# New instruction orders on TensorE, ScalarE, VectorE and GpSimd for a one-core gated-attention and FP4 feed-forward block

### Which function is being tuned?

```python
q, k, v = heads(Wq), heads(Wk), heads(Wv)
k = k / jnp.maximum(jnp.linalg.norm(k, axis=-1, keepdims=True), 1e-12)
gamma = jax.nn.sigmoid(Wg * k + bg)
lam = jax.nn.sigmoid(Wl * k + bl)
rho = (1.0 - lam) * gamma
def step(S, inp):
    q_t, k_t, v_t, r_t = inp
    S = rho_col * S + (1.0 - rho_col) * (v_t[..., None] * k_t[..., None, :])
    return S, jnp.einsum('bhv,bhvk->bhk', q_t, S)
x = _layernorm(x + scan(step) @ Wo.T)
def fp4_quant_dequant(x):              # blocks of 16 along the last dim
    scale = jnp.maximum(jnp.max(jnp.abs(xb), axis=-1, keepdims=True) / 6.0, 1e-12)
    idx = jnp.searchsorted(_MID, jnp.abs(xb / scale))
    return _GRID[idx] * jnp.sign(xb) * scale
h = silu(fp4_linear(x, w_gate)) * fp4_linear(x, w_up)        # 128 -> 352
x = _layernorm(x + fp4_linear(h, w_down))                    # 352 -> 128
```

### What does the change do?

Only the order of the calls in the four straight lists changes; every call, its operands and its semaphore waits stay. The new lists came from a plan whose rule for which VectorE and GpSimd instructions exclude each other was corrected, searched on the mean of four plans with scattered durations. Most of the moves lie in the attention and in its overlap with the first six pairs. VectorE's and ScalarE's lists change most; the pairs from 6 to 11 keep their order but for small swaps. GpSimd's list changes in seven places.

```diff
@@ TensorE @@
             k_proj(0, 0)
+            v_proj(0, 0)
             sum_squares(0, 0)
-            v_proj(0, 0)
             q_proj(0, 0)
             k_proj(1, 1)
             scores(0, 0, 1)
             sum_squares(1, 1)
+            v_proj(1, 1)
+            q_proj(1, 1)
+            k_proj(2, 0)
             scores(0, 0, 0)
-            q_proj(1, 1)
-            v_proj(1, 1)
-            k_proj(2, 0)
+            sum_squares(2, 0)
+            scores(1, 1, 1)
             scores(1, 1, 0)
-            scores(1, 1, 1)
-            sum_squares(2, 0)
-            v_proj(2, 0)
-            turn_u(0, 0)
             q_proj(2, 0)
             k_proj(3, 1)
+            turn_u(0, 0)
+            sum_squares(3, 1)
             y_sums(0, 0)
-            sum_squares(3, 1)
+            q_proj(3, 1)
             o_proj(0, 0)
-            q_proj(3, 1)
+            v_proj(2, 0)
...
@@ ScalarE @@
             log_decay(0, 0)
+            cross(0, 0, 1)
             log_ss(1, 1)
             root_k(1, 1)
-            cross(0, 0, 1)
+            copy_v(1, 1)
+            copy_q(1, 1)
+            exp_gam(1, 1)
+            exp_rho(0, 0)
+            square_k(2, 0)
+            exp_grow(0, 0)
+            exp_lam(1, 1)
             cross(0, 0, 0)
-            copy_q(1, 1)
-            exp_rho(0, 0)
-            copy_v(1, 1)
-            exp_lam(1, 1)
+            log_ss(2, 0)
             exp_anchor(0, 0)
-            square_k(2, 0)
+            root_k(2, 0)
+            log_decay(1, 1)
+            square_w()
             exp_fall(0, 0)
-            exp_grow(0, 0)
-            exp_gam(1, 1)
+            square_k(3, 1)
+            copy_q(2, 0)
+            copy_u(0, 0)
+            exp_gam(2, 0)
+            exp_lam(2, 0)
+            log_ss(3, 1)
+            log_decay(2, 0)
+            exp_rho(1, 1)
             cross(1, 1, 1)
-            log_ss(2, 0)
-            log_decay(1, 1)
-            root_k(2, 0)
-            square_w()
...
@@ VectorE @@
             max_w()
+            norm_k(0, 0)
             pad_w()
-            norm_k(0, 0)
             mask(0, 0, 1)
+            scan(0, 0)
+            mark(0, 0)
+            norm_k(1, 1)
             invert_w()
-            scan(0, 0)
+            middle(0, 0)
+            centre(0, 0)
+            tail(0, 0)
             mask(0, 0, 0)
-            norm_k(1, 1)
-            tail(0, 0)
+            write(0, 0)
+            gaps(0, 0)
             norm_w()
-            mark(0, 0)
-            middle(0, 0)
-            gaps(0, 0)
-            centre(0, 0)
-            write(0, 0)
+            norm_k(2, 0)
+            scan(1, 1)
+            middle(1, 1)
             mask(1, 1, 1)
-            scan(1, 1)
-            norm_k(2, 0)
             mask(1, 1, 0)
-            middle(1, 1)
             tail(1, 1)
+            mark(1, 1)
             centre(1, 1)
...
@@ GpSimd @@
             grow_u(3, 1)
             root_var(1, 1)
             sum_logs(5, 1)
+            quantise_w()
             grow_u(4, 0)
             root_var(2, 0)
-            quantise_w()
             sum_logs(6, 0)
+            root_var(3, 1)
             grow_u(5, 1)
-            root_var(3, 1)
             quantise_x(0, 0)
...
```

More of the change, by code:

```diff
@@ L604, in _ @@
             k_proj(7, 1)
+            q_proj(6, 0)
             turn_u(4, 0)
@@ L608, in _ @@
             y_sums(4, 0)
+            scores(6, 0, 1)
+            q_proj(7, 1)
             scores(6, 0, 0)
-            scores(6, 0, 1)
             o_proj(4, 0)
-            q_proj(7, 1)
+            turn_gate_up()
             turn_u(5, 1)
@@ L627, in _ @@
             o_proj(6, 0)
+            turn_down_weight()
             gate(1, 1)
@@ L656, in _ @@
             up(5, 1)
+            gate(5, 1)
+            down(2, 0)
             turn_x(6, 0)
-            down(2, 0)
             gate(6, 0)
+            turn_h1(3, 1)
             turn_h0(3, 1)
-            turn_h1(3, 1)
             up(6, 0)
@@ L664, in _ @@
             turn_x(7, 1)
+            turn_h1(4, 0)
             gate(7, 1)
-            turn_h1(4, 0)
             turn_h0(4, 0)
             up(7, 1)
+            turn_x(8, 0)
             down(4, 0)
-            turn_x(8, 0)
             gate(8, 0)
@@ L1010, in _ @@
+            copy_q(2, 0)
[5 more added lines that the diff above has]
+            exp_rho(1, 1)
+            cross(1, 1, 1)
+            copy_q(3, 1)
+            root_k(3, 1)
             exp_anchor(1, 1)
-            root_k(3, 1)
             exp_fall(1, 1)
             exp_grow(1, 1)
+            copy_v(2, 0)
             exp_rho(2, 0)
-            copy_q(3, 1)
+            cross(1, 1, 0)
+            exp_gam(3, 1)
@@ L1016, in _ @@
             square_k(4, 0)
-            cross(1, 1, 0)
             exp_lam(3, 1)
-            exp_gam(3, 1)
-            log_ss(4, 0)
             cross(2, 0, 1)
             log_decay(3, 1)
+            log_ss(4, 0)
             copy_u(1, 1)
             exp_anchor(2, 0)
+            copy_v(3, 1)
             root_k(4, 0)
-            copy_v(3, 1)
             exp_grow(2, 0)
             exp_fall(2, 0)
-            cross(2, 0, 0)
+            copy_q(4, 0)
             exp_lam(4, 0)
             exp_rho(3, 1)
+            square_k(5, 1)
@@ L1032, in _ @@
             exp_gam(4, 0)
-            copy_q(4, 0)
-            square_k(5, 1)
-            copy_u(2, 0)
+            cross(2, 0, 0)
             log_decay(4, 0)
             cross(3, 1, 1)
+            copy_u(2, 0)
             exp_grow(3, 1)
+            exp_anchor(3, 1)
             log_ss(5, 1)
[L1040 to L1043, removed]
             copy_v(4, 0)
             cross(3, 1, 0)
+            root_k(5, 1)
+            exp_rho(4, 0)
@@ L1046, in _ @@
+            exp_fall(3, 1)
             exp_gam(5, 1)
             exp_lam(5, 1)
+            copy_q(5, 1)
             square_k(6, 0)
+            log_decay(5, 1)
+            cross(4, 0, 1)
             copy_u(3, 1)
-            copy_q(5, 1)
-            log_decay(5, 1)
+            log_ss(6, 0)
+            root_k(6, 0)
+            exp_anchor(4, 0)
+            copy_v(5, 1)
             exp_grow(4, 0)
[L1053 to L1056, removed]
@@ L1057, in _ @@
             cross(4, 0, 0)
-            copy_v(5, 1)
+            square_x(0, 0)
+            exp_gam(6, 0)
             exp_fall(4, 0)
             exp_rho(5, 1)
-            square_x(0, 0)
+            cross(5, 1, 1)
             exp_lam(6, 0)
-            exp_gam(6, 0)
             log_decay(6, 0)
-            cross(5, 1, 1)
+            copy_q(6, 0)
             square_k(7, 1)
-            copy_q(6, 0)
             copy_u(4, 0)
+            exp_anchor(5, 1)
             copy_v(6, 0)
-            exp_anchor(5, 1)
@@ L1071, in _ @@
             log_ss(7, 1)
+            root_k(7, 1)
             cross(5, 1, 0)
-            root_k(7, 1)
             exp_fall(5, 1)
             exp_grow(5, 1)
+            exp_rho(6, 0)
+            copy_q(7, 1)
             exp_gam(7, 1)
             exp_lam(7, 1)
-            exp_rho(6, 0)
+            log_decay(7, 1)
             cross(6, 0, 1)
             copy_u(5, 1)
-            log_decay(7, 1)
-            copy_q(7, 1)
+            exp_anchor(6, 0)
             cross(6, 0, 0)
+            exp_grow(6, 0)
@@ L1116, in _ @@
             square_h(2, 0)
+            copy_res(0, 0)
             base_h(2, 0)
             copy_x(4, 0)
-            copy_res(0, 0)
             square_res(0, 0)
+            copy_h1(1, 1)
+            square_x(5, 1)
             silu_gate(4, 0)
-            square_x(5, 1)
-            copy_h1(1, 1)
+            copy_h0(1, 1)
             square_h(3, 1)
-            copy_h0(1, 1)
             base_h(3, 1)
+            copy_res(1, 1)
             copy_x(5, 1)
-            copy_res(1, 1)
             square_res(1, 1)
             square_x(6, 0)
-            silu_gate(5, 1)
+            copy_h1(2, 0)
             norm_out(0, 0, 0)
             copy_h0(2, 0)
-            copy_h1(2, 0)
-            norm_out(1, 1, 0)
+            silu_gate(5, 1)
             square_h(4, 0)
@@ L1143, in _ @@
             copy_h1(3, 1)
-            silu_gate(6, 0)
+            norm_out(1, 1, 0)
             square_h(5, 1)
             base_h(5, 1)
+            copy_res(3, 1)
             copy_x(7, 1)
-            copy_res(3, 1)
-            square_res(3, 1)
+            square_res(2, 0)
             copy_h1(4, 0)
-            copy_h0(4, 0)
             square_x(8, 0)
             silu_gate(7, 1)
+            copy_h0(4, 0)
+            norm_out(2, 0, 1)
+            square_res(3, 1)
+            copy_x(8, 0)
             square_h(6, 0)
-            norm_out(2, 0, 1)
+            base_h(6, 0)
             copy_res(4, 0)
-            copy_x(8, 0)
-            base_h(6, 0)
             square_x(9, 1)
+            silu_gate(8, 0)
+            copy_h1(5, 1)
+            copy_h0(5, 1)
             norm_out(3, 1, 1)
-            copy_h1(5, 1)
-            silu_gate(8, 0)
-            copy_h0(5, 1)
+            square_h(7, 1)
+            copy_x(9, 1)
```

(232 more changed lines are left out.)

72 lines of the change are left out of this document (27 added, 45 removed).

### What did one profiled run look like?

The page is one execution under the profiler, slowest core; times in us unless marked ns, Lnnn a source line. Parts: engine busy times, 40 slices in busy tenths (PEclk is TensorE's granted clock), DMA queues, the critical chain, the costliest instruction groups (busy, mean ns, idle before and its releaser), DMA issues.

```text
span 199.5 us, 3897 instructions
## 1 busy us (share of the span) xinstructions
PE 170.1 (85%) x1038; PEld 114.2 (57%) x1039; DVE 172.0 (86%) x467; ACT 163.4 (82%) x362; POOL 110.6 (55%) x148
## 2 busy tenths in 40 slices
PE   7889787999995899899878798988999989997750
PEld 2234253575663557676535566675767767676640
DVE  1359499999999999999999999999999999979730
ACT  2499999999998789673467869988998999898991
POOL 0002426263658095660176798876878877794460
PEclk9999999999999999999999999999999999999997
DMA  6996000000000000000000001001000100010112
GB/s 169 380 304 189 0 3 3 0 0 3 0 0 2 5 0 2 3 0 2 0 0 0 3 2 54 0 0 56 0 26 28 31 26 7 21 30 28 48 37 62
DMA packets 7356, 7.61 MB, mean 38 GB/s; under 512 B 608, under 2 KB 5920, under 8 KB 7200
## 3 DMA queue, kind: packets, MB, share of 16 engines
q1 hardware_dynamic: 6624, 6.46, 10.6%
q10 hardware_dynamic: 704, 0.84, 1.4%
HBM read 5.20 MB, written 2.10 MB: 37 GB/s over the span
## 4 chain that ended last, share of the span: by engine, by line
DVE 42%; issue 21%; POOL 11%; ACT 9%; PE 9%; DMA 3%; SPq 1%; DVEq 1%; POOLq 0%; ACTq 0%
DVE ps L1533 5%; DVE ps L1552 4%; DVE cum L1396 4%; DMA w_raw<-w_up 3%; DVE h_sum L1558 3%; POOL rstd L2076 3%; DVE ps L1483 2%; PE ps L513 2%; DVE x_sum L1521 2%; DVE x L1474 2%; DVE wr L1427 2%; DVE stats L1461 2%; DVE x_norm L1516 2%; POOL h_round L2092 2%; DVE a_sb L1435 2%
## 5 line engine op out<-in xcount | busy, mean ns | idle before, releaser
L2056 POOL TENSOR_TENSOR log_inv<-log_gates 128x512 f32<-128x512 f32 x8 | 10.2, 1273 | 40.7 <-DVE cum L1396 40.7
L513 PE MATMUL ps<-wdT,hqT 128*128 128x130 f32 x180 | 25.7, 278 | 3.5 <-ACT hqT L892 2.1
L513 PEld LDWEIGHTS ps<-wdT,hqT 128*128 128x128 f32 x180 | 22.6, 190 | 6.3 <-ACT hqT L892 3.4
L470 PE MATMUL ps<-wgT,xqT 128*128 128x352 f32 x64 | 22.3, 471 | 3.2 <-ACT xqT L871 3.2
L2092 POOL TENSOR_TENSOR h_round<-h_magic,h_sum 128x704 f32<-128x704 f32 x14 | 23.5, 1679 | 2.1 <-DVE h_sum L1558 2.1
L482 PE MATMUL ps<-wuT,xqT 128*128 128x352 f32 x64 | 22.1, 468 | 1.5 <-DVE h_sum L1558 1.5
L2086 POOL TENSOR_TENSOR b_q<-x_round,block_scale 128x256 f32<-128x256 f32 x16 | 10.0, 624 | 22.1 <-DVE x_round L1527 22.1
L2099 POOL TENSOR_TENSOR b_q<-h_round,block_scale 128x704 f32<-128x704 f32 x14 | 19.4, 1387 | 0.8
L470 PEld LDWEIGHTS ps<-wgT,xqT 128*128 128x128 f32 x64 | 10.9, 190 | 8.1 <-ACT xqT L871 4.6
L2064 POOL TENSOR_TENSOR u_sb<-wr,grow 128x256 f32<-128x256 f32 x16 | 11.5, 743 | 6.3 <-ACT grow L816 4.6
L482 PEld LDWEIGHTS ps<-wuT,xqT 128*128 128x128 f32 x64 | 11.0, 190 | 6.8 <-issue 3.1
(11 more groups left out here) (167 smaller groups left out, 518.3 us busy)
## 6 DMA issues: line engine op xcount, KB each, us to landing
out<-y_out SPq DMA_DIRECT2D x15, 128.0 KB, 1.8
xT<-x_by_feature SPq DMA_DIRECT2D x1, 1536.0 KB, 8.3
xT<-x_by_feature ACTq DMA_DIRECT2D x2, 256.0 KB, 4.9
wqkv<-w_qkv SPq DMA_DIRECT2D x1, 192.0 KB, 3.9
consts<-const SPq DMA_DIRECT2D x1, 192.0 KB, 4.2
w_raw<-w_down ACTq DMA_DIRECT2D x1, 176.0 KB, 4.6
w_raw<-w_up ACTq DMA_DIRECT2D x1, 128.0 KB, 4.1
w_raw<-w_gate SPq DMA_DIRECT2D x1, 128.0 KB, 4.9
```

The lines of the kernel that those rows point to most:

```text
L470: mm = pe.matmul(ps_g[:, t, :], xqT[:, p, t, :], wgT[:, :], start=True, stop=True)
L513: pe.matmul(ps_dn[:, t, :], hqT[0:rows, p, t, c, :], wdT[0:rows, c, :], start=(c == 0), stop=False, skip_group_check=True)
```

### How fast was the old version?

| | before |
|---|---|
| time, median of 3 runs | 201.85 us (201.42 to 202.74) |
| profiled execution, its time / its span | 201.24 us / 199.5 us |
| TensorE busy | 170.1 us (85%) |
| VectorE busy | 172.0 us (86%) |
| ScalarE busy | 163.4 us (82%) |
| GpSimd busy | 110.6 us (55%) |
| chain that ended last | VectorE 42%, issue 21%, GpSimd 11%, ScalarE 9%, TensorE 9% |

### What was predicted before the run?

VectorE was taken to set the time between about 30 and 180 us. Gains of 1.5 us at the start and 2.0 us from stretched instructions, less 1.0 us of new waits, gave 199.3 us, range 195.8 to 202.6 us.

### What happened to the run time?

The edit saved 1.0% of the run time.

The kernel takes 200.0 us (median; 199.4 to 200.78) against 202.3 us for the kernel before in the same comparison: a ratio of 0.9899 with a 95% interval of 0.9859 to 0.9939. That is 2.3 us less where 2.5 us less were forecast.

What follows compares the result with a forecast made beforehand.

Steps and rivals of the forecast that it cites:

- Held instructions: VectorE instructions stretched beside GpSimd, such as the write of `wr`: of 5 to 6 us lost, about 2 us recovered.
- a third to a half: Share of the 5 to 6 us lost in stretched VectorE instructions that the new order should recover, about 2 us.
- many meetings would only change partner: Many collisions of stretched VectorE instructions would merely change partner, so only about 2 us is recovered.
- The start: VectorE's 2.95 us idle before the second group's scan: earlier ScalarE log and other ready work win about 1.5 us.
- The steady pairs from 6 to 11: Pairs 6 to 11 keep nearly the same order and their length.
- New waits: Waits from orders planned for other durations, no place named: give back about 1 us.
- the tail: The kernel's end, a chain of dependent steps: moves by tenths.
- The strongest way to be slower: Weight product delays `grow_u` of group 4 and its projections, VectorE stalls, collisions stay: adds about 2 us, 203.9 us.

### Why was the prediction right, and which of its terms were not?

The kernel went from 202.3 to 200.0 us (ratio 0.9899, interval 0.9859 to 0.9939), and the forecast was 199.3 us from 201.85 us. **The main cause of the gain is that between 49 and 70 us, where VectorE is full (9.97 of 10 us busy from 60 to 70 us), its instructions are no longer held up by running GpSimd instructions.** The `fall` product is a VectorE call that comes once in each group of the attention. In the trace of the kernel before it takes 21.11 us from that of group 2 to that of group 4, with some 3.0 us of held time in three instructions: 2.0 us in the write of `wr`, 0.5 us in a small subtraction (`gap_tail`) and 0.4 us in a block normalisation. In the kernel after it takes 18.74 us, with 0.2 us of held time. The three other traced kernels that keep this part of the new order take 18.73 to 18.80 us, at full clock in the start or not.

Two runs show the cause from both sides. In the old order, moving only the copy of the marks and the write of `wr` of group 5 behind the residual, a mask and the statistics, which ran at their usual length beside GpSimd's weight product, gave 199.41 us against 202.11 us; the write fell from 2.68 to 0.68 us, and the stretch to 19.14 us. In the new order, putting only GpSimd's weight product back gave 201.79 us, some 1.6 to 1.8 us more; a two-element subtraction took 2.11 us beside it in place of 0.15 us, and the next `fall` product started 2.0 us later.

Point by point:

- **Held instructions, forecast about 2.0 us: right, measured 2.4 us.** The prediction read a 2.68 us write beside a 2.15 us weight product as a loss of 2.0 us on the path. With the two calls moved the stretch was 2.0 us shorter. It put all stretched instructions at 5 to 6 us and expected a third to a half of that back; this share was not worked out from the new lists, so that it fits is partly luck. It also said that many meetings would only change partner. They did: the scans of group 7 now take 2.72 us beside GpSimd's product `u_sb`, about 1.36 us more than four free scans, and all scans together grew from 11.3 to 12.5 us. VectorE's busy time fell by 2.0 us in all: 4.0 us went from the writes and `gap_tail`, the scans took back 1.2 us, and the rest is small changes of many groups.
- **The start, forecast 1.5 us earlier: wrong.** The step that failed was to count VectorE's 2.95 us of idle time before the second group's scan as time on the path. ScalarE, which makes the scan's input, is full from 20 to 30 us before and after (10.00 of 10 us). The wait before that scan fell to 0.39 us, and nothing was won by it: VectorE now waits longer for TensorE before the masks (4.2 us in all in that trace and 2.8 us in two others at full clock, before 2.1 us). In the traced execution, in which TensorE's clock fell at the start, the `fall` product of group 2 was 1.25 us later. In two executions of nearly the same order at full clock it started at 49.08 us, 0.4 us later than before (with the first projection of the values put back behind the sum of squares), and at 48.44 us, 0.2 us earlier (with the late swaps put back on all engines, which leaves the start as it is). The order of the start is worth about nothing.
- **The steady pairs from 6 to 11, said to keep their length: right up to pair 10, and the pairs behind had no term.** From the silu product of pair 6, a VectorE call that comes once in each pair, to that of pair 10 the kernel takes 23.22 us, before 23.30 us. The lead of 1.2 us at pair 10 was then gone at pair 13. The prediction had no term for the swaps that the lists make in pairs 9 to 15, the late swaps. From pair 12 to pair 13 it takes 6.54 us and not 5.81 us, because a scale that waits for GpSimd was set ahead of the next normalisation, and that follows directly on the reciprocal it needs. With these swaps put back on VectorE alone the kernel took 198.76 us against 202.11 us (ratio 0.9836, interval 0.9802 to 0.9871); with them put back on all engines it took 198.94 us, where the new order with its late swaps kept and one early TensorE swap undone took 199.84 us in the same comparison.
- **New waits, forecast 1.0 us: about right in size, at a place not named.** They are the late loss of 1.2 us.

So the sum came out near the mark partly because errors offset: the start gave nothing and not 1.5 us, the held instructions gave 0.4 us more than forecast, the tail gave 0.5 us where tenths were expected, and the late loss stood in for the 1.0 us of new waits. These places do not add up to the 2.3 us between the medians either: in the traces the new order ends 0.5 us ahead, and 1.3 us ahead with one early TensorE swap undone and the clock full at the start. The traced execution of the kernel before was, at 201.24 us, shorter than all four behind its 202.3 us. What its longer executions lost, no trace shows. So it is in part luck that the median fell by nearly what was forecast; the mechanism of the held instructions was right.

The strongest way to be slower was looked for in the right stretch: it feared that the earlier weight product would delay GpSimd's growth of group 4 and VectorE with it. That call did end later (the last part of `u_sb` started at 62.02 us and not 60.16 us), and VectorE stayed full.

The Trainium skill, page "SBUF — State Buffer", section "Who interferes with whom", says that VectorE and GpSimd share a pair of ports under an exclusive lock, that a VectorE instruction with two SBUF inputs contends with a GpSimd instruction that reads SBUF, and that copies and scalar forms in a mode with two ports contend as well. The traces agree: beside the 2.15 us weight product a write and a subtraction (two SBUF inputs) took 2.68 and 2.11 us and the copy of the marks (one) 2.16 us, and the residual, the mask and the statistics (one input in SBUF, where there is a second it is in PSUM) ran at 0.68, 0.68 and 0.86 us.

What stays open: no run took the start's order alone, so its near-zero worth rests on traces; the 0.5 us of the tail was seen in one pair of traces only; and no run freed the small subtraction or the block normalisation alone, so their part in the 2.4 us is read from the traces.

### What carries over to other kernels?

When an engine is full, look in its list for instructions that are far longer than others of their form, and see what ran at that moment on the engine that can hold them. To clear such a meeting, put instructions there that cannot be held, for as long as the other engine runs, since the hold passes to the next one that can: moving the write alone gave nothing clear of noise (ratio 0.9976, interval 0.9943 to 1.0009), moving the copy of the marks with it gave 1.8 us in the traces (ratio 0.9866). The idle time that VectorE lost at the start was worth nothing here, where ScalarE was full. A small swap in a steady loop is worth checking by the distance from one round to the next: 6.54 us and not 5.81 us showed the late loss.

### What did the runs show of the hardware that was not expected?

How long a small instruction is held is set by what is left of the other engine's instruction, not by its own size: a copy of 1,024 elements and a subtraction of 256, 0.16 and 0.15 us otherwise, took 2.16 and 2.11 us beside the 2.15 us product.

The granted clock of TensorE fell to 0.50, its 1.2 GHz level, for some 3 us from 11 us on in the traced executions of the new order, of the one with the weight product put back and of the one with VectorE's late swaps put back, and held 1.00 there in the others. With the weight product put back it fell once more in the stretch from 80 to 90 us (0.85 on average), behind the 2.0 us that were lost before 71 us. In the new order TensorE had been busy 0.07 of the microsecond before, but so had it been in the old order with two calls moved, which kept 1.00. The two kernels with late swaps put back have the same lists at the start, and one fell where the other did not. So the order of the start alone does not settle it. The fall goes with a microsecond or more: of these two the silu product of pair 10 came at 148.53 us in the trace with the fall and at 147.32 us in the one without. What sets it off stays open.
